# A graph network's gate layer in straight code, two pairs of edge tiles to a turn, with each kind of step done for both

## The chip, the core and the metric

The kernel runs on one core of a Trainium2 chip. Its engines are TensorE (PE; PEld is its weight load), VectorE (DVE), ScalarE (ACT), GpSimd (POOL) and SyncE (SP), each with an instruction stream of its own; they meet at semaphores. The metric is the device time of one execution in microseconds, as the median of several runs.

## What is computed

Four graph layers one after the other over 2500 nodes of 256 features and 80,000 edges sorted by target, each followed by a residual and a layer norm. The change is in the last one, the gate layer (L3):

```python
src, dst = (edge_index[0], edge_index[1])
ei = jnp.concatenate([x[src], edge_attr], axis=-1)        # 256 + 64 features
core = jnp.maximum(ei @ W1 + b1, 0.0) @ W2 + b2
gate = jax.nn.sigmoid(ei @ Wg + bg)
msg = gate * core
agg = jax.ops.segment_sum(msg, dst, num_segments=x.shape[0])
out = agg + x
```

All inputs are fp32.

## The kernel before

The 80,000 edges are 625 tiles of 128, worked on as 313 pairs (NG = 313, G = 2 tiles to a pair). The node half of both first products is multiplied once per node ahead of this stage and lies in a table `p_table` of 512 columns (256 for W1, 256 for Wg, biases included). The stage `edges_gate` then does, for a pair u:

- **indices** (ScalarE, L1724 to L1728): two columns of node numbers to `idx`. **Gathers** (GpSimd, `gather_pair`, L268): two indirect DMAs of 128 rows of 2 KB into `rows`, a ring of R = 4 pairs. **attr** (SyncE): the transposed edge attributes, also a ring of four, written to both halves of the partitions.
- **stack_up** (ScalarE) and **stack_low** (VectorE): the attributes as a rounded high part (type `FP32R`) over partitions 0 to 63, and the rest, the low part, over 64 to 127.
- **hidden** (TensorE): into the PSUM bank `p_hid`, four transposes of gathered rows (fp32) and four products of `w_high` and `w_low` with the stack (FP32R). **gates**: four such products into `p_gate`.
- **relu** (ScalarE): `p_hid` to `hidT`. **gate sum** (VectorE): `p_gate` plus gathered rows to `gsum`. **sigmoid** (ScalarE) to `gate`.
- **times_w2** (TensorE): a bias product of 512 columns (FP32R), then four products of `hidT` and `w2` in fp32, which the trace shows as eight passes, into `p_core`. **message** (VectorE): `p_core` times `gate` to `msg`.
- **split_high** (ScalarE) and **split_low** (VectorE): the message as high and low FP32R parts into rings of GRING = 24 pairs.
- **one_hots** (VectorE, L275): two 128 x 128 one-hot matrices of the targets in a window of 128 nodes. **segment** (TensorE): four FP32R products that scatter a pair into `seg`. **accumulate** (VectorE, L283, "add"): `seg` onto the window's rows of `agg`.

The scatter steps s run from 0 to STEPS - 1 = 331, 19 more than pairs, as a pair can touch more than one window. Which pair of the ring and which window a step has is only known at run time: the class `Slots` reads a word of four 5-bit slots from `slot_row`, `Windows` a word of eight steps' windows from `win_row`, into a register. In static code both read a word for every step.

`pairs(eng, slots=GRING)` gives the order: 24 pairs as straight code, then a hardware loop of 12 turns of 24 pairs, then pair 312. Within a turn, TensorE does hidden(u), gates(u), times_w2(u - 1), segment(u - 2). VectorE does stack_low(u + 1), split_low(u - 2), one_hots(u), gate sum(u), message(u - 1), add(u - 3). ScalarE does stack_up(u + 1), relu(u), indices(u + 3), sigmoid(u), split_high(u - 1). `stack`, `hidT`, `gsum`, `gate`, `msg`, the three PSUM tensors and `seg` are double; `hot` has R = 4 places. Each engine does its steps in this order; a wait holds whatever stands behind it on that engine. After the pairs the remaining segments, one-hots and adds run alone. GpSimd adds `beta` to `xs` (20 instructions, L1717) as soon as its gathers are issued. Then comes `nodes_gate`, the norm.

Of the kernel before, what the change touches and what calls it, by code (L numbers as in the profile page):

```python
# [204 lines left out]
class Windows:  # L205
# [5 lines left out]
    def __init__(self, k, eng, lag):  # L211
        self.k, self.eng, self.lag = k, eng, lag

    def __call__(self, u, j):
        place = 0 if isinstance(u, int) else j % WORD
# [9 lines left out]
class Slots:  # L225
# [5 lines left out]
    def __init__(self, k, eng, lag):  # L231
        self.k, self.eng, self.lag = k, eng, lag

    def __call__(self, u, j):
        place = 0 if isinstance(u, int) else j % SLOTS
        if place == 0:
            self.word = self.eng.value_load(self.k.slot_row[0:1, bass.DynSlice(u - self.lag, 1)], min_val=0, max_val=2 ** (SLOT * SLOTS) - 1)
        return self.eng.snap((self.word >> (SLOT * place)) & (2 ** SLOT - 1)).with_bounds(min_val=0, max_val=GRING - 1)
# [1420 lines left out]
def edges_gate(nc, k, sb, ps, sem):  # L1659
# [5 lines left out]
    with ctx:  # L1665
        def tmp(name, shape, dt=FP32):
            return ctx.enter_context(nc.sbuf_tensor(name, shape, dt))
        rows = tmp("l3_rows", [P, R, G, 2 * D])
        attr = tmp("l3_attr", [P, R, G, P])
        stack = tmp("l3_stack", [P, 2, G, P], FP32R)  # L1670
        hot = tmp("l3_hot", [P, R, G, P], FP32R)
# [22 lines left out]
        def turn(i, j):  # L1694

            return i * (GRING // R) + j // R

        with nc.Block() as block:
# [21 lines left out]
            def _(act):  # L1720
                AHEAD = 3
# [8 lines left out]
                def stack_up(u, i, j):  # L1730
                    act.wait_ge(attr_in[j % R], turn(i, j) * 32 + 32)
                    wait(act, gate_made, u - 1)
                    F(stack[:, j % 2, :, :], attr[:, j % R, :, :], ACT.Copy).then_inc(stack_high, 1)

                def split_high(u, j):
# [3 lines left out]
                    F(high[:, j % GRING, :, :], msg[:, j % 2, :, :], ACT.Copy).then_inc(high_in, 1)  # L1739
# [5 lines left out]
                stack_up(0, 0, 0)  # L1745
                for u, i, j in pairs(act, slots=GRING):
                    b = j % 2
                    if not isinstance(u, int) or u + 1 < NG:
                        stack_up(u + 1, i + (j + 1) // GRING, (j + 1) % GRING)
                    act.wait_ge(hid_made, u + 1)  # L1750
                    wait(act, core_made, u - 1)
                    F(hidT[:, b, :, :, :], p_hid[b][:, :, :].rearrange("p c (g e) -> p c g e", e=P), ACT.Relu).then_inc(hid_in, 1)
                    if not isinstance(u, int) or u + AHEAD < NG:
# [286 lines left out]
```

## Time and profile before

| | |
|---|---|
| median of 3 runs | 4310.2 us (4308.26 to 4311.28) |
| the profiled execution | 4294.0 us, of which its span is 4292.2 us |
| granted clock of TensorE over the span | 0.954 of 2.4 GHz |
| busy: PE, DVE, ACT, POOL | 86%, 69%, 40%, 58% of the span |
| gate stage, first sigmoid to last | 2961.68 to 4215.61 us |
| its last scatter | 4247.97 us |

The profile is of one execution. Times in its rows are microseconds from the span's start. L12 is line 12 of the kernel. Busy time leaves out the sequencer's own work (register, branch and semaphore instructions, which some views list with a q, as PEldq). A matmul's record is longer than its share of the array, because matmuls are pipelined: the distance from one start to the next is what it takes. "[0.68 <-ACT l_stack L1733]" is idle time ahead of an instruction and what ended it; "issue" is idle time in which the engine waited for nothing that the profile shows.

### The profile page before, as it was taken

The numbers are of one execution on the slowest core, as the hardware profiler recorded it, in microseconds if no ns is written. First come the engines' busy times: TensorE is split into PE (matmuls) and PEld (weight loads), VectorE is DVE, ScalarE is ACT, GpSimd is POOL, SyncE is SP. The second block draws the span as 40 slices with busy tenths as digits, with TensorE's granted clock in tenths as the row PEclk, the third lists the DMA queues.
The fourth block names the chain that finished last, engine by engine and source line by source line (L and its number), as shares of the span: only waits on it lengthen the run. The fifth ranks groups of instructions, "written<-read, shape, count | busy, mean of one in ns | idle before, by whom it ended". The sixth has DMA issues, their size and how long they took to land. (4 is left out here: it accounts for less than half of the span.)

```text
span 4292.2 us, 99058 instructions
## 1 busy us (share of the span) xinstructions
PE 3696.5 (86%) x19251; PEld 3121.0 (73%) x19252; DVE 2942.1 (69%) x9798; ACT 1709.9 (40%) x5137; POOL 2477.0 (58%) x2653
## 2 busy tenths in 40 slices
PE   8999999899999999776777777738999999999995
PEld 6777777677777777665556656525989888989884
DVE  5544444566666666877778777777877777777777
ACT  1111111221122121864555555564555555555552
POOL 7777777457777775007777777603444444444442
PEclk9999999999999999987999999978999999999996
DMA  8888877357777875013333333304655555555551
GB/s 252 260 249 246 244 235 234 99 164 232 233 235 235 236 232 174 1 24 99 106 106 106 106 107 106 88 1 141 172 164 164 163 156 163 163 164 164 164 163 51
DMA packets 435368, 687.09 MB, mean 160 GB/s; under 512 B 72912, under 2 KB 331179, under 8 KB 435115
## 3 DMA queue, kind: packets, MB, share of 16 engines
q0 software_dynamic: 142048, 415.74, 35.2%
q1 hardware_dynamic: 247995, 227.86, 17.2%
q10 hardware_dynamic: 45072, 41.05, 2.8%
q14 instruction: 207, 1.70, 0.1%
q8 instruction: 46, 0.75, 0.1%
HBM read 630.27 MB, written 54.08 MB: 159 GB/s over the span
## 5 line engine op out<-in xcount | busy, mean ns | idle before, releaser
L268 POOL DMA_INDIRECT l_rows<-p_table,l_idx x626 | 593.9, 949 | 665.0 <-ACT l_idx L255 562.1
L268 POOL DMA_INDIRECT l_rows<-x_table,l_idx x664 | 629.6, 948 | 261.7 <-issue 174.0
L275 DVE TENSOR_SCALAR l_hot<-iota,rel_t 128x128 f32<-128x128 f32 (+1 forms) x2664 | 676.9, 303 | 71.6 <-issue 65.1
L268 POOL DMA_INDIRECT l_rows<-h_table,l_idx x626 | 598.8, 957 | 203.1 <-issue 157.9
L268 POOL DMA_INDIRECT l_rows<-in_x,l_idx x626 | 593.3, 948 | 194.8 <-issue 189.9
L283 DVE TENSOR_TENSOR agg<-agg,l_seg 128x257 f32 (+1 forms) x1328 | 553.4, 417 | 194.8 <-issue 134.2
L1847 PE MATMUL l_p_core<-w,l_hidT 128*128 128x256 f32 x2504 | 593.6, 380 | 0.0
L1319 PE MATMUL l_seg<-l_rows,l_hot 128*128 128x257 f32 x1328 | 381.7, 413 | 207.8 <-DVE agg L283 181.4
L1847 PEld LDWEIGHTS l_p_core<-w,l_hidT 128*128 128x128 f32 x2504 | 477.2, 191 | 64.1
L536 PE MATMUL l_prod<-we,l_attr 128*128 128x256 f32 x1878 | 462.0, 383 | 4.6 <-issue 4.6
L836 PE MATMUL l_prod<-we,l_attr 128*128 128x256 f32 x1878 | 457.9, 380 | 0.0
L1319 PEld LDWEIGHTS l_seg<-l_rows,l_hot 128*128 128x128 f32 x1328 | 239.2, 200 | 274.3 <-issue 125.1
L1757 ACT ACTIVATE l_gate<-l_gsum 128x512 f32<-128x512 f32 x313 | 198.1, 633 | 575.3 <-DVE l_gsum L1797 575.3
L544 PE MATMUL l_seg<-l_rows,l_hot 128*128 x1328 | 356.0, 390 | 66.7 <-DVE l_hot L275 27.5
L536 PEld LDWEIGHTS l_prod<-we,l_attr 128*128 128x128 f32 x1878 | 359.5, 191 | 57.0 <-issue 4.9
L846 PE MATMUL l_seg<-l_msg,l_hot 128*128 x1328 | 364.5, 397 | 33.9 <-issue 18.1
L493 DVE TENSOR_TENSOR l_made<-l_prod,be 128x256 f32<-128x256 f32 x313 | 132.1, 422 | 354.7 <-DMA e_table<-l_made 284.0
L836 PEld LDWEIGHTS l_prod<-we,l_attr 128*128 128x128 f32 x1878 | 335.0, 191 | 41.0
L255 ACT ACTIVATE l_idx<-src_p 128x2 int32 (+1 forms) x628 | 123.6, 198 | 571.5 <-DVE l_msg L811 560.3
L544 PEld LDWEIGHTS l_seg<-l_rows,l_hot 128*128 128x128 f32 x1328 | 243.9, 191 | 142.1 <-issue 112.5
L846 PEld LDWEIGHTS l_seg<-l_msg,l_hot 128*128 128x128 f32 x1328 | 230.0, 189 | 143.8 <-issue 120.8
L809 DVE TENSOR_TENSOR l_msg<-l_made,l_rows 128x256 f32 (+1 forms) x313 | 134.5, 430 | 263.9 <-DMA l_rows<-h_table,l_idx 262.5
(332 smaller groups left out, 7734.6 us busy)
## 6 DMA issues: line engine op xcount, KB each, us to landing
l_attr<-in_ea SPq DMA_DIRECT2D x626, 192.0 KB, 3.4
e_table<-l_made ACTq DMA_DIRECT2D x313, 128.0 KB
l_made<-e_table SPq DMA_DIRECT2D x313, 128.0 KB
l_attr<-in_ea SPq DMA_DIRECT2D x626, 64.0 KB
l_rows<-x_table,l_idx POOLq DMA_INDIRECT x664
l_rows<-in_x,l_idx POOLq DMA_INDIRECT x626, 4.1
l_rows<-h_table,l_idx POOLq DMA_INDIRECT x626
l_rows<-p_table,l_idx POOLq DMA_INDIRECT x626
```

The costliest lines, as they stand in the source:

```text
L268: nc.gpsimd.indirect_dma_start(rows[:, j, e, :], None, table, bass.IndirectOffsetOnAxis(idx[:, j, e:e + 1], 0)).then_inc(gathered[j], 16)
L275: last = nc.vector.tensor_scalar(hot[:, j, e, :], k.iota[:, :], col(k.rel_t, s * G + e), None, ALU.is_equal)
L283: nc.vector.tensor_tensor(at(k.agg, w, width), at(k.agg, w, width), seg[:, 0:width], ALU.add).then_inc(added, 1)
L493: V.tensor_tensor(made[:, j % MADE, :], prod[j % BANKS][:, 0:D], k.be[:, :], ALU.add).then_inc(made_in, 1)
L536: last = nc.tensor.matmul(prod[j % BANKS][:, 0:D], attr[:, j, c, :], k.we[:, c, :], start=(c == 0), stop=(c == KC1 - 1))
L544: last = nc.tensor.matmul(seg[j % BANKS][:, 0:AW], hot[:, j, e, :], rows[:, bass.DynSlice(slot, 1), e, :].rearrange("p o f -> p (o f)"), s ...
L809: nc.vector.tensor_tensor(out[:, :, 0, :].rearrange("p o f -> p (o f)"), made[:, j, :], rows[:, j, 0, :], ALU.mult)
L836: last = mm(prod[j][:, 0:D], attr[:, j, c, :], k.we[:, c, :], start=False, stop=(c == KC1 - 1))
L846: last = mm(seg[j][:, 0:D], hot[:, j, e, :], msg[:, bass.DynSlice(slot, 1), e, :].rearrange("p o f -> p (o f)"), start=(e == 0), stop=(e = ...
L1319: last = mm(seg[j % 2][:, 0:AW], hot[:, j, e, :], rows[:, j, e, :], start=(e == 0), stop=(e == G - 1))
L1757: F(gate[:, b, :, :], gsum[:, b, :, :], ACT.Sigmoid).then_inc(gate_in, 1)
L1847: last = mm(p_core[b][:, e, :], hidT[:, b, c, e, :], k.w2[:, c, :], start=False, stop=(e == G - 1 and c == DC - 1))
```

## The change

ScalarE, VectorE and TensorE lose their loop: all 313 pairs are straight code. SyncE and GpSimd keep theirs. A turn is now two pairs, `first` and `first + 1`, and each kind of step is done for both: TensorE does times_w2 of the two pairs before (without the bias), the transposes of both (new function `turn_rows`, split off `hidden`), hidden of both, gates of both, segment of the pairs four and three back, and the bias products of both (new `bias`, ahead of the next turn's times_w2). VectorE does stack_low of both, then adds, messages, one-hots and low halves of the older pairs in turn, then gate sums of both; adds lag six steps. ScalarE does split_high of the two older pairs, relu of both, stack_up of the next two, sigmoid of both, and indices four pairs ahead. `hot` has 6 places. `Slots` and `Windows` read a word only each fourth and eighth step. In `hidden`, one `start` and one `stop` flag serve the whole bank.

```diff
@@ class Windows
     def __call__(self, u, j):
-        place = 0 if isinstance(u, int) else j % WORD
+        place = j % WORD
+        if isinstance(u, int):
+            place = (u - self.lag) % WORD if self.unrolled else 0
@@ class Slots
-    def __call__(self, u, j):
-        place = 0 if isinstance(u, int) else j % SLOTS
+    def __call__(self, s):
+        place = s % SLOTS
...
@@ edges_gate
+        HOTS = 6
-        hot = tmp("l3_hot", [P, R, G, P], FP32R)
+        hot = tmp("l3_hot", [P, HOTS, G, P], FP32R)
...
+        def both(first):
+
+            return [u for u in (first, first + 1) if 0 <= u < NG]
...
@@ scalar
-                AHEAD = 3
+                AHEAD = 4
...
-                stack_up(0, 0, 0)
-                for u, i, j in pairs(act, slots=GRING):
...
+                for u in range(2):
+                    stack_up(u)
+                for first in range(0, NG + 2, 2):
+                    for u in both(first - 2):
+                        split_high(u)
+                    for u in both(first):
+                        relu(u)
+                    for u in both(first + 2):
+                        stack_up(u)
+                    for u in both(first):
+                        sigmoid(u)
+                    for u in both(first + AHEAD):
+                        indices(u, u)
@@ vector
+                for first in range(0, NG + 2, 2):
+                    old = both(first - 2)
+                    for u in both(first):
+                        stack_low(u)
+                    add(first - 6)
+                    for u in old[0:1]:
+                        message(u)
+                    add(first - 5)
+                    one_hots(nc, k, first, first % HOTS, hot, hot_ready)
+                    for u in old[0:1]:
+                        split_low(u)
+                    for u in old[1:2]:
+                        message(u)
+                    one_hots(nc, k, first + 1, (first + 1) % HOTS, hot, hot_ready)
+                    for u in old[1:2]:
+                        split_low(u)
+                    for u in both(first):
+                        gate_sum(u)
+                made = first + 2
+                for s in range(made, STEPS):
+                    add(s - 6)
+                    one_hots(nc, k, s, s % HOTS, hot, hot_ready)
+                for s in range(STEPS - 6, STEPS):
+                    add(s)
@@ tensor
+                def turn_rows(u):
+
+                    pe.wait_ge(gathered[u % R], u // R * 16 * G + 16 * G)
                     wait(pe, hid_in, u - 1)
                     for c in range(DC):
-                        f = slice(c * P, (c + 1) * P)
                         for e in range(G):
-                            mm(p_hid[b][:, c, e * P:(e + 1) * P], rows[:, j % R, e, f], k.ident[:, :], is_transpose=True, start=(e == 0), stop=False)
+                            mm(p_hid[u % 2][:, c, e * P:(e + 1) * P], rows[:, u % R, e, c * P:(c + 1) * P], k.ident[:, :], is_transpose=True,
+                               start=(c == 0 and e == 0), stop=False)
+
+                def hidden(u):
+                    pe.wait_ge(stacked, u + 1)
+                    for c in range(DC):
                         for part in (w_high, w_low):
...
+                def bias(u):
+                    wait(pe, msg_ready, u - 1)
+                    mm(p_core[u % 2][:, :, :], k.ones_r[:, :], bias_hl[:, :, :], start=True, stop=False)
...
-                for u, i, j in pairs(pe, slots=GRING):
-                    hidden(u, i, j)
-                    gates(u, j)
-                    if reached(u, 1):
-                        times_w2(u - 1, (j - 1) % 2)
-                    if reached(u, 2):
-                        segment(u - 2, (j - 2) % GRING, chosen(u, j))
-                times_w2(NG - 1, (NG - 1) % 2)
-                for s in range(NG - 2, STEPS):
-                    segment(s, s, chosen(s + 2, 0))
+                for first in range(0, NG + 2, 2):
+                    for u in both(first - 2):
+                        times_w2(u)
+                    for u in both(first):
+                        turn_rows(u)
+                    for u in both(first):
+                        hidden(u)
+                    for u in both(first):
+                        gates(u)
+                    for u in both(first - 4):
+                        segment(u)
+                    for u in both(first):
+                        bias(u)
+                for s in range(first - 2, STEPS):
+                    segment(s)
```

## Rows read from the trace of the kernel before

**Rows 1.** Windows: stretch, length, busy us (instructions) per engine, clock, DMA share, GB/s
```profile
2950.00:2961.00 11.00, 2.79 (x12) 2.53 (x12) 3.72 (x9) 4.16 (x13) 6.21 (x6) 0.54 0.70 187
2961.00:3053.00 92.00, 91.92 (x599) 85.23 (x600) 74.86 (x165) 51.91 (x121) 46.58 (x50) 1.00 0.62 175
3053.00:4195.00 1142.00, 1107.24 (x7094) 1020.80 (x7094) 887.84 (x1988) 609.71 (x1420) 537.73 (x568) 0.99 0.57 164
```

**Rows 2.** One tile's instructions (l_gate), 3053 to 4195 us: ns min/median/max, first and last start
```profile
L1757 ACT ACTIVATE l_gate<-l_gsum x284: 629/632/640, 3052.4 to 4191.7; 128x512 f32<-128x512 f32 x142
```

**Rows 3.** Timeline, ScalarE: start us, length us, instruction [idle before <-releaser]
```profile
2968.60 0.63 ACT L1757 ACTIVATE l_gate<-l_gsum 128x512 f32<-128x512 f32 x1 [1.67 <-DVE l_gsum L1797]
...
3141.13 0.63 ACT L1757 ACTIVATE l_gate<-l_gsum 128x512 f32<-128x512 f32 x1 [1.67 <-DVE l_gsum L1797]
...
3149.59 0.63 ACT L1757 ACTIVATE l_gate<-l_gsum 128x512 f32<-128x512 f32 x1 [5.89 <-DVE l_gsum L1797]
...
4110.20 0.63 ACT L1757 ACTIVATE l_gate<-l_gsum 128x512 f32<-128x512 f32 x1 [1.67 <-DVE l_gsum L1797]
...
4118.86 0.63 ACT L1757 ACTIVATE l_gate<-l_gsum 128x512 f32<-128x512 f32 x1 [6.16 <-DVE l_gsum L1797]
```

**Rows 4.** Waits, 3000 to 4190 us: us in total, times, longest us
```profile
DVE l_stack L1769 <- issue: 43.1, 11, 4.2
```

**Rows 5.** Timeline, TensorE, one pair
```profile
3503.80 1.89 PE L1847 MATMUL l_p_core<-w,l_hidT 128*128 128x256 f32 x8
3505.34 0.47 PE L1859 MATMUL l_seg<-l_high,l_hot 128*128 x1
3505.64 0.28 PE L1859 MATMUL l_seg<-l_low,l_hot 128*128 x1
...
3506.00 0.38 PE L1828 MATMUL l_p_hid<-ident,l_rows 128*128 128x128 f32 x2
...
3506.33 0.28 PE L1830 MATMUL l_p_hid<-l_stack,l_w_low 128*128 128x256 f32 x1
...
3507.38 0.40 PE L1844 MATMUL l_p_core<-l_bias,ones_r 128*128 128x512 f32 x1
```

**Rows 6.** Timeline, VectorE, one pair
```profile
3505.73 0.69 DVE L1776 TENSOR_TENSOR l_msg<-l_p_core,l_gate 128x512 f32<-128x512 f32 x1
3506.34 0.41 DVE L283 TENSOR_TENSOR agg<-agg,l_seg 128x256 f32 x1
3507.42 0.42 DVE L1769 TENSOR_TENSOR l_stack<-l_attr,l_stack 64x256 fp32r<-64x256 f32 x1 [0.68 <-ACT l_stack L1733]
3507.88 0.69 DVE L1781 TENSOR_TENSOR l_low<-l_msg,l_high 128x512 fp32r<-128x512 f32 x1
3508.48 0.52 DVE L275 TENSOR_SCALAR l_hot<-iota,rel_t 128x128 fp32r<-128x128 f32 x2
3508.93 0.68 DVE L1797 TENSOR_TENSOR l_gsum<-l_p_gate,l_rows 128x512 f32<-128x512 f32 x1
```

**Rows 7.** Timeline, GpSimd, its first gather of a loop turn
```profile
3520.24 0.94 POOL L268 DMA_INDIRECT l_rows<-p_table,l_idx  x1 [1.67 <-ACT l_idx L255]
```

**Rows 8.** One line's instructions (one-hots), 4195 to 4219 us
```profile
L275 DVE TENSOR_SCALAR l_hot<-iota,rel_t x8: 281/708/2054, 4198.3 to 4214.3; 128x128 fp32r<-128x128 f32 x8
```

**Rows 9.** Timeline, GpSimd and TensorE, the stage's start
```profile
2955.86 0.94 POOL L268 DMA_INDIRECT l_rows<-p_table,l_idx  x1 [0.30 <-issue]
...
2961.08 0.44 PE L1828 MATMUL l_p_hid<-ident,l_rows 128*128 128x128 f32 x2 [0.58 <-DMA l_rows<-p_table,l_idx]
```

**Rows 10.** Timeline, TensorE, scatters at the stage's end
```profile
4222.62 0.58 PE L1859 MATMUL l_seg<-l_high,l_hot 128*128 x1
...
4223.94 0.58 PE L1859 MATMUL l_seg<-l_high,l_hot 128*128 x1
```

**Rows 11.** One line's instructions (words of slots), 4219 to 4250 us
```profile
L237 PEldq TENSOR_LOAD <-slot_row x20: 295/300/310, 4220.2 to 4246.1; - x20
```

**Rows 12.** One line's instructions (gathers), 2951 to 4201 us
```profile
L268 POOL DMA_INDIRECT l_rows<-p_table,l_idx x626: 940/945/1459, 2951.6 to 4199.8; - x157
```

More of the change, by code:

```diff
@@ L1692, in edges_gate @@
              "core_made", "msg_ready", "high_in", "low_in", "summed", "added"))
-        def turn(i, j):
-            return i * (GRING // R) + j // R
+        def both(first):
+            return [u for u in (first, first + 1) if 0 <= u < NG]
         with nc.Block() as block:
@@ L1775, in message, with split_low, gate_sum, add @@
                     wait(dve, low_in, u - 1)
-                    V.tensor_tensor(msg[:, b, :, :], p_core[b][:, :, :], gate[:, b, :, :], ALU.mult).then_inc(msg_ready, 1)
-                def split_low(u, j):
+                    V.tensor_tensor(msg[:, u % 2, :, :], p_core[u % 2][:, :, :], gate[:, u % 2, :, :], ALU.mult).then_inc(msg_ready, 1)
+                def split_low(u):
                     dve.wait_ge(high_in, u + 1)
-                    V.tensor_tensor(low[:, j % GRING, :, :], msg[:, j % 2, :, :], high[:, j % GRING, :, :].bitcast(FP32), ALU.subtract).then_inc(low_in, 1)
+                    V.tensor_tensor(low[:, u % GRING, :, :], msg[:, u % 2, :, :], high[:, u % GRING, :, :].bitcast(FP32), ALU.subtract).then_inc(low_in, 1)
+                def gate_sum(u):
+                    dve.wait_ge(gate_made, u + 1)
+                    wait(dve, gate_in, u - 1)
+                    V.tensor_tensor(gsum[:, u % 2, :, :], p_gate[u % 2][:, :, :], rows[:, u % R, :, D:2 * D], ALU.add).then_inc(gsum_in, 1)
+                def add(s):
+                    if 0 <= s < STEPS:
+                        accumulate(nc, k, dve, s, there(s, 0), seg[s % 2], D, summed, added)
                 split.on_vector(nc, dve)
@@ L1785, in _ @@
                 V.tensor_tensor(w_low[:, :], k.we3[:, :], w_high[:, :].bitcast(FP32), ALU.subtract).then_inc(w_low_in, 1)
-                stack_low(0, 0)
-                for u, i, j in pairs(dve, slots=GRING):
-                    b = j % 2
-                    if not isinstance(u, int) or u + 1 < NG:
-                        stack_low(u + 1, j + 1)
-                    if reached(u, 2):
-                        split_low(u - 2, (j - 2) % GRING)
-                    one_hots(nc, k, u, j % R, hot, hot_ready)
-                    dve.wait_ge(gate_made, u + 1)
-                    wait(dve, gate_in, u - 1)
-                    V.tensor_tensor(gsum[:, b, :, :], p_gate[b][:, :, :], rows[:, j % R, :, D:2 * D], ALU.add).then_inc(gsum_in, 1)
-                    if reached(u, 1):
-                        message(u - 1, 1 - b)
-                    if reached(u, 3):
-                        accumulate(nc, k, dve, u - 3, there(u, j), seg[1 - b], D, summed, added)
@@ L1802, in _ @@
-                message(NG - 1, (NG - 1) % 2)
-                split_low(NG - 2, NG - 2)
-                split_low(NG - 1, NG - 1)
-                for s in range(NG, STEPS):
-                    one_hots(nc, k, s, s % R, hot, hot_ready)
-                    accumulate(nc, k, dve, s - 3, there(s, 0), seg[(s - 3) % 2], D, summed, added)
-                for s in range(STEPS - 3, STEPS):
-                    accumulate(nc, k, dve, s, there(s + 3, 0), seg[s % 2], D, summed, added)
+                for first in range(0, NG + 2, 2):
[16 more added lines that the diff above has]
+                        gate_sum(u)
```

78 lines of the change are left out of this document (32 added, 46 removed).

## The prediction

> **What bounds the kernel now.** I read the page first, for the stages, then the gate stage's windows, its loop turns, one pair of tiles on each engine, and last its start and end. In the windows [rows 1] the reader is to see that TensorE is busy 91.92 of 92 us in the first 24 pairs, which stand ahead of the loop, and 1107 of 1142 us in the looped part, at full clock in both: this stage is TensorE's. The sigmoids of ScalarE, one to a pair, count the pairs [rows 2]: 284 of them from 3052.4 to 4191.7 us, so 283 steps in 1139.3 us, 4.026 us each. Before the loop it goes faster: from the sigmoid at 2968.60 (the third pair) to the one at 3052.4, 22 steps take 83.8 us, 3.81 each [rows 2, 3]. The difference is mostly the loop's turn: the step from 3141.13 to 3149.59 is 8.46 us and the last such, 4110.20 to 4118.86, is 8.66 [rows 3]; there are eleven in the stretch, 96 us apart, 8.65 us on average. At each VectorE stands still for up to 4.2 us with nothing to wait for ("issue"), eleven times, 43.1 us in all [rows 4].
>
> Is the 3.81 the array's own? In one pair [rows 5] the 8 passes of times_w2 begin at 3503.80; two scatter products later it is 3505.64, 1.84 us. The passes stand (1.89 - 0.38) / 7 = 0.216 us apart and a 256-column product of the rounded type takes 0.118 (3505.64 to 3506.00 is three of them, 0.36): 8 x 0.216 + 0.118 = 1.85. So going from the four-byte product to the rounded one costs nothing, although the first scatter product starts at 3505.34 and the next only 0.30 us later. From 3506.00, two transposes and w_high reach 3506.33: 2 x 0.108 + 0.118. The sum for a pair is 8 x 0.216 + 4 x 0.108 + 12 x 0.118 + 0.237 (the bias, 3507.38 to the next pass at 3507.62) = 3.81 us. The array has no gap that an order could close.
>
> Beside it runs a second chain of nearly the same length [rows 6]: VectorE starts a message at 3505.73, the add 0.61 later, then stands 0.68 us for ScalarE's copy of the next stack, which is queued there behind the high half of that message; stack, then low 0.46 later, hots 0.60, gate sum 0.45, and the next message some 0.62 after it: 3.82 us round, without the array in it. That is why the looped pairs creep at 3.83 to 3.84 rather than 3.81: (1139.3 - 11 x 8.65) / 272 = 3.84.
>
> **Part 1: the loop goes on ScalarE, VectorE and TensorE.** The program becomes straight code there; SP and GpSimd keep their loops of 24 pairs. If every step of the stretch costs the array's 3.81, it takes 283 x 3.81 = 1078.2 us instead of 1139.3: **61.1 us less**, of which 11 x (8.65 - 3.81) = 53.2 are the turns. The first 24 pairs are the row for straight code: 3.81 without a stall. SP's and GpSimd's loops turn as before. GpSimd's loop turns at pair 144, whose first gather at 3520.24 was released by ScalarE's indices after 1.67 us of idle time like any other [rows 7]; so I cost its turn at nothing; without that cover it would be at most a turn's 4.8 us less the 2 us in which it is idle in a turn of two pairs, twelve times, 34 us.
>
> The five steps after 4191.7 take 23.9 us (last sigmoid 4215.6) against 5 x 3.81 = 19.1. Part of this stays: GpSimd's twenty additions of beta run there and stretch VectorE's one-hots from 281 ns to a median of 708 and once to 2054 [rows 8]. I give 3 of the 4.8 us to these, so **1.9 us less**.
>
> **Part 2: two pairs to a turn, by kind.** TensorE does the same products: 2 x 3.81 = 7.62 us a turn. With 0 where times_w2 of the first old pair starts, it goes: w2 to 3.45, transposes to 4.32, hidden to 5.26, gates to 6.20, scatters of the pairs four and three back to 7.14, bias to 7.62. What it waits for:
> - The message of the first old pair starts at 1.73 + 0.2 (a result is told some 0.2 us after the last start) = 1.93. VectorE then does add 0.42, hots 0.45, low 0.60, message 0.61, hots 0.45, and stands about 0.3 us for ScalarE's second high half (0.63 us, as long as a sigmoid [rows 3], begun when the message ends); low to 6.0, which is when gates are told (5.73 + 0.2). Two gate sums, two stacks, one add: 6.0 + 2 x 0.63 + 2 x 0.46 + 0.42 = 8.6. The next message can start at 7.62 + 1.93 = 9.55. VectorE has **0.9 us to spare in 7.62**, where now it has none in the chain.
> - ScalarE: high halves to 5.3, two relus to 6.3 (needed at 7.62 and 9.35), two stacks to 6.9, two sigmoids to 8.1 (needed at 9.55), two indices to 8.5. The second relu is queued behind the high halves and the stacks behind the relus; nobody waits for either before 9.35.
> - The scatters want low halves a turn old and adds from 1.0 and 3.0 us: met. Six one-hot buffers instead of four carry the longer distance.
>
> So I take nothing for part 2 beyond letting the array run at 3.81, already counted. Its bounds are -0.02 x 313 = -6 us and the rivals below.
>
> **Part 3: the start.** The first transposes wait for gathers. The gather that starts at 2955.86 is the last of the second pair, and its transposes start at 2961.08 [rows 9]. Until then TensorE now does the whole first pair's hidden and gates; after the change it can only transpose the first pair, because the order is transposes of both, hidden of both. That moves 4 + 4 products of 0.118 us behind the wait, 1.0 us, and likely at half clock: the granted clock was 0.54 between 2950 and 2961 [rows 1], while the records after 2961.08 are at full speed because the engine had just worked. Between 1 us (clock up) and 7 us (six us of work at half speed); I take **3.5 us more**.
>
> **Part 4: the end.** 21 scatters follow the last message. Their steps are some 1.35 us (4222.62 to 4223.94 is one, 1.32 [rows 10]), three times the products' 0.47: TensorE's sequencer is the limit. In each it reads a word of slots from SBUF, 300 ns, 20 times [rows 11]. The new Slots reads one word per four steps even in straight code, so 15 of 20 reads go: 4.5 us; VectorE's words go likewise (one per eight), with VectorE at 0.9 us a step. The last pair's drain is shorter as two scatters stand behind w2 instead of one: 1 us. **5.5 us less**, between 0 (another wait fills the place) and 10 (VectorE's 0.9 becomes the pace).
>
> **Sum:** -61.1 - 1.9 + 3.5 - 5.5 = -65 us. The profiled execution took 4294.0 us, so 4229; the median of the runs shown is 4310.2, 16 us above that execution, and I apply the difference to it: **4245 us**. The case's own range is 4238 to 4256.
>
> **Rivals.**
> *Gathers come too late (slower).* Now two gathers are asked for in each pair; after, the indices of two pairs come at 8.1 us, four gathers follow from about 9.1, each 0.94 us with 0.30 between [rows 9], the fourth starts at 12.8 and its rows are wanted at 2 x 7.62 + 3.45 + 0.43 = 19.1. The ring of four row buffers allows no earlier request. The chain is closed: gate sum, sigmoids, indices, gathers, landing L, transposes, hidden, gates, gate sum two turns on: 8.9 + L us for 15.24. It binds from L = 6.4 and makes the kernel slower than now from L = 7.3. At the start, with six gathers in a row, I read L up to 5.2 (2955.86 to 2961.08, [rows 9]). At L = 8.0 a turn is 8.45 us, 156 x 0.83 = 130 us more than forecast: 4375. For it speaks that four gathers now run beside VectorE's one-hots and low halves; against it that the transfer engines are busy 0.57 of the time [rows 1]. Chance 0.05.
> The Trainium skill, SBUF — State Buffer, section "SBUF: two separate sides", says that GpSimd can't write gather descriptors while VectorE runs an operation in its two-port mode. It is a rule against this change, since four gathers in a row fall beside such operations, and by it the time would be this rival's. The trace speaks for little of it: of the stage's 626 gathers half take up to 945 ns, the least 940 [rows 12], though some begin beside one-hots now.
>
> *One of VectorE's or ScalarE's waits is longer than I have.* The 0.9 us goes and a turn becomes 8.0: 156 x 0.35 = 55 us back, 4300. Each hand-over in my chain would have to cost 0.1 us more. Chance 0.10 for some of it (4256 to 4301), 0.03 for more.
>
> *Grouping by kind saves array time.* If the 0.30 us from the first scatter product to the second [rows 5] held a cost of changing type, 0.30 - 0.118 = 0.18 us, then three changes a pair (to the scatter, and from transposes to w_high twice) become one a turn: 0.18 x 2.5 x 313 = 141 us more, 4104. The sums of spacings above leave no room for it. Chance 0.04.
>
> *The loop's turn isn't the jump but something in code that also happens in straight code.* Then the 53 us stay in part: 4290 to 4310. The first 24 pairs have none. Chance 0.05, and half of it counts as no change.
>
> **How the numbers follow.** Forecast 0.73. Range 4234 to 4275: it leaves out some 0.2 (the upper part of the waits, the gathers, the grouping). A measurement of this kernel tells about 0.2% (9 us) from no change. Faster 0.89, same 0.03, slower 0.08.
>
> **What would show it.** Right: no step of 8.6 us between sigmoids, pairs of pairs 7.62 apart, TensorE without idle time, VectorE idle before message, scatter steps of 1.1 us at the end. Wrong: TensorE idle before transposes, released by a gather; or idle before times_w2, released by ScalarE; or "issue" gaps anywhere in the straight code.

## The result and the profile after

The changed kernel takes 4245.9 us (median of four runs, 4242.33 to 4252.27) against 4309.7 in the same comparison: 0.9854 of the time, 95% interval 0.9836 to 0.9871. The forecast was 4245. Its profiled execution took 4242.33 us with a span of 4240.6. The total was met; the parts below show that this was partly luck.

The windows of the changed kernel (columns as in [rows 1]):

```profile
2950.00:2970.00 20.00, 8.13 (x36) 7.39 (x37) 5.80 (x14) 6.95 (x18) 7.79 (x8) 0.66 0.56 158
3060.00:4140.00 1080.00, 1080.00 (x7052) 1001.89 (x7051) 872.36 (x1975) 581.30 (x1411) 564.49 (x564) 1.00 0.61 173
```

Its sigmoids, as in [rows 2], then the one-hots of the last pairs, as in [rows 8], and the words of slots read at the end, as in [rows 11] (ns min/median/max, first and last start):

```profile
L1752 ACT ACTIVATE l_gate<-l_gsum x313: 612/617/631, 2969.3 to 4168.2; 128x512 f32<-128x512 f32 x157
```

```profile
L277 DVE TENSOR_SCALAR l_hot<-iota,rel_t x8: 272/698/2037, 4150.5 to 4166.3; 128x128 fp32r<-128x128 f32 x8
```

```profile
L239 PEldq TENSOR_LOAD <-slot_row x5: 299/302/303, 4173.0 to 4192.2; - x5
```

TensorE is busy 1080 of 1080 us where [rows 1] had 1107 of 1142. All 313 sigmoids lie between 2969.3 and 4168.2; a turn of two pairs takes 7.66 us (median), and from the second to the one before pair 308 none takes longer than 7.67. The one-hots at the end are stretched as before, and 5 words are read there instead of 20.

The waits of the gate stage, 2950 to 4200 us (us in total, times, longest):

```profile
ACT l_high L1742 <- DVE l_msg L1786: 554.7, 312, 3.1
POOL l_rows L270 <- ACT l_idx L257: 428.1, 156, 9.8
DVE l_msg L1786 <- PE l_p_core L1868: 171.5, 155, 2.7
...
DVE l_low L1791 <- ACT l_high L1742: 48.3, 157, 0.3
...
PE l_p_hid L1843 <- DMA l_rows<-p_table,l_idx: 13.3, 3, 11.0
```

The 43.1 us of "issue" in [rows 4] are gone. VectorE now stands before the first message of each turn (171.5 us in 155 waits, 1.1 each) and before the second low half, for the high half (48.3 in 157, 0.3 each): the two places that the forecast named, with 0.9 and 0.3. TensorE waits for gathered rows at the start only. One turn of VectorE:

```profile
3222.69 0.69 DVE L1786 TENSOR_TENSOR l_msg<-l_p_core,l_gate 128x512 f32<-128x512 f32 x1 [1.10 <-PE l_p_core L1868]
3223.30 0.41 DVE L285 TENSOR_TENSOR agg<-agg,l_seg 128x256 f32 x1
3223.62 0.55 DVE L277 TENSOR_SCALAR l_hot<-iota,rel_t 128x128 fp32r<-128x128 f32 x2
3224.08 0.69 DVE L1791 TENSOR_TENSOR l_low<-l_msg,l_high 128x512 fp32r<-128x512 f32 x1
3224.69 0.68 DVE L1786 TENSOR_TENSOR l_msg<-l_p_core,l_gate 128x512 f32<-128x512 f32 x1
3225.29 0.47 DVE L277 TENSOR_SCALAR l_hot<-iota,rel_t 128x128 fp32r<-128x128 f32 x2
3226.07 0.69 DVE L1791 TENSOR_TENSOR l_low<-l_msg,l_high 128x512 fp32r<-128x512 f32 x1 [0.31 <-ACT l_high L1742]
```

**A ruler for the rest.** The first gather of the gate stage starts anywhere between 2951 and 2973 us in the fourteen profiles of this case, though nothing ahead of it was changed. So the versions are compared by their time from the first gather to the end of the span, and by its parts, each the difference of two starts in the trace: *start* (first gather to the first pass of times_w2), *main* (to the first pass of pair 304), *last* (to the last pass of all), *end* (to the last add). The norm behind it takes 43.6 us in every one. The last column is the share of full clock that TensorE was granted in the part *end* (1.00 is 2.4 GHz, 0.50 is 1.2 GHz). Each row is one profile. All times in us:

| version | first gather | to the end | start | main | last | end | clock in the end |
|---|---|---|---|---|---|---|---|
| before | 2951.6 | 1340.6 | 11.2 | 1219.3 | 35.6 | 31.0 | 0.55 |
| before, again (b_again) | 2973.4 | 1341.7 | 11.2 | 1220.5 | 35.5 | 31.0 | 0.60 |
| changed | 2954.1 | 1286.5 | 14.0 | 1164.3 | 38.2 | 26.5 | 0.63 |
| changed, again (a_again) | 2966.6 | 1282.3 | 13.3 | 1164.6 | 36.1 | 24.6 | 0.93 |
| old order, straight (u_old_order) | 2953.5 | 1279.8 | 11.0 | 1160.0 | 34.4 | 30.9 | 0.59 |
| the same with words (w_old_words) | 2953.9 | 1274.5 | 11.4 | 1161.0 | 33.2 | 25.3 | 0.87 |
| the same, beta spread (best_old) | 2962.7 | 1276.9 | 11.0 | 1165.6 | 30.7 | 26.1 | 0.74 |
| changed, beta spread (s_beta) | 2963.5 | 1276.7 | 13.9 | 1164.4 | 30.5 | 24.2 | 1.00 |
| changed, first turn in old order (f_start) | 2970.4 | 1285.3 | 11.1 | 1165.9 | 37.1 | 27.6 | 0.62 |
| changed, halves apart (g_halves) | 2971.0 | 1285.8 | 13.2 | 1166.0 | 36.2 | 26.8 | 0.68 |
| changed, a read per step (r_reads) | 2963.8 | 1300.5 | 14.0 | 1174.9 | 36.9 | 31.1 | 0.55 |
| changed, 3 more one-hots (v_plus3) | 2970.6 | 1288.7 | 14.0 | 1166.4 | 37.5 | 27.3 | 0.61 |
| changed, 7 more (v_plus7) | 2963.0 | 1310.6 | 13.5 | 1184.4 | 41.3 | 27.8 | 0.50 |
| old order, 1 more a pair (o_plus1) | 2969.7 | 1333.8 | 11.4 | 1209.1 | 38.7 | 30.9 | 0.56 |

In the two kernels that were profiled twice the main part repeats within 1.2 us, the last pairs and the end within 2.1. From the first gather the change brings 54 to 59 us. The two medians are 64 us apart; the other 5 to 10 us are not from the gate stage.

The end has a scatter of its own, and it goes with the last column. With a word of slots read for every scatter it takes 30.9 to 31.1 us (before, b_again, u_old_order, r_reads, o_plus1). With a word for four it takes from 27.8 us, at a granted clock of 0.50, down to 24.2 at 1.00.

### The profile page after: what moved, and what is told of

The parts are those of the page before. It is cut to its first block and busy times, and to the rows that moved or that the text cites. A ratio compares the mean times of both kernels' runs of the same rounds, so it can differ in the third digit from the quotient of the medians.

```text
span 4240.6 us, 96760 instructions
## 1 busy us (share of the span) xinstructions
PE 3681.9 (87%) x19251; PEld 3109.3 (73%) x19252; DVE 2938.7 (69%) x9798; ACT 1683.8 (40%) x5135; POOL 2516.6 (59%) x2653
## 5 line engine op out<-in xcount | busy, mean ns | idle before, releaser
L270 POOL DMA_INDIRECT l_rows<-p_table,l_idx x626 | 626.3, 1000 | 580.4 <-ACT l_idx L257 428.1
L1868 PE MATMUL l_p_core<-w,l_hidT 128*128 128x256 f32 x2504 | 568.3, 380 | 2.3 <-ACT l_hidT L1747 2.3
L1742 ACT ACTIVATE l_high<-l_msg 128x512 fp32r<-128x512 f32 x313 | 197.7, 631 | 554.8 <-DVE l_msg L1786 554.7
L257 ACT ACTIVATE l_idx<-src_p 128x2 int32<-128x2 int32 (+1 forms) x626 | 107.5, 196 | 577.3 <-DVE l_msg L813 566.0
L1786 DVE TENSOR_TENSOR l_msg<-l_p_core,l_gate 128x512 f32<-128x512 f32 x313 | 215.3, 688 | 172.5 <-PE l_p_core L1868 171.5
```

The lines of the kernel that those rows point to most:

```text
L270: nc.gpsimd.indirect_dma_start(rows[:, j, e, :], None, table, bass.IndirectOffsetOnAxis(idx[:, j, e:e + 1], 0)).then_inc(gathered[j], 16)
L1742: F(high[:, u % GRING, :, :], msg[:, u % 2, :, :], ACT.Copy).then_inc(high_in, 1)
L1786: V.tensor_tensor(msg[:, u % 2, :, :], p_core[u % 2][:, :, :], gate[:, u % 2, :, :], ALU.mult).then_inc(msg_ready, 1)
L1868: last = mm(p_core[u % 2][:, e, :], hidT[:, u % 2, c, e, :], k.w2[:, c, :], start=False, stop=(e == G - 1 and c == DC - 1))
```

## The experiments

### The kernel before, again

> The kernel before, unchanged, for a second profiled execution. The forecast was made against an execution of 4294.0 us whose other runs had a median of 4310.2, and took the 16 us between them as an offset that stays. If that execution was simply a fast one, its runs scatter and this profile can lie anywhere between 4294 and 4312; if a profiled execution is always below its other runs by 16 us, this one is at 4294 again. In either case: loop turns of 8.4 to 8.9 us between sigmoids, and the pairs between them 3.83 to 3.84 us apart.

Its profiled execution had a span of 4315.1 us; ten runs had a median of 4310.5 (4301.7 to 4316.9). So the 16 us between the first profile of before and its other runs were no offset that belongs to profiling. From the first gather the two profiles agree to 1.1 us, and their first gathers start 22 us apart: the difference lies in the stages ahead of the gate. The loop turns are 8.4 to 9.3 us, one of them longer than expected, and the pairs between them 3.84 us apart.

### The loop alone

```diff
-                for u, i, j in pairs(act, slots=GRING):
+                for u, i, j in pairs(act, slots=GRING, static=NG // GRING):
...   (the same on VectorE and TensorE; without a turn left, pairs() writes no loop)
```

> Part 1 alone: the kernel before with ScalarE's, VectorE's and TensorE's loops of the gate stage written out, order, buffers and reads of slots and windows unchanged. Theory (the turns are the loop's own): no step between sigmoids over 5 us in the stretch that was looped, 11 x 4.8 = 53 us less, and the pairs stay at 3.83 to 3.84 us because the chain through VectorE and ScalarE stays; start and end as before: 4255 to 4258 us. Rival 1 (the jump is something that also happens in straight code): steps of 8 us stay, 4290 to 4310. Rival 2 (the grouping by kind brought a large part of what the change gained): over 4265.

Measured: 4251.1 us against 4309.9, ratio 0.9873 (0.985 to 0.9897), and 1279.8 from the first gather. Its window (columns as in [rows 1]), its sigmoids, and VectorE's wait from 3060 to 4120 us:

```profile
3053.00:4120.00 1067.00, 1067.00 (x6993) 995.68 (x6992) 895.34 (x1958) 599.30 (x1397) 531.19 (x560) 1.00 0.62 173
```

```profile
L1759 ACT ACTIVATE l_gate<-l_gsum x313: 630/633/636, 2963.5 to 4158.0; 128x512 f32<-128x512 f32 x157
```

```profile
DVE l_stack L1771 <- ACT l_stack L1735: 100.2, 264, 0.4
```

TensorE is busy for the whole window. From the third pair to pair 309 no sigmoid stands over 3.9 us behind the one before. This one part brings 61 to 62 us from the first gather, more than the whole change (54 to 59): rival 1 and rival 2 fall. The theory was 4 us short, because the pairs go at 3.817 us (7.633 for two), not at the 3.83 to 3.84 of the looped code.

### A change of type

```diff
+                        for part in (w_high, w_low):     # back inside the loop over c, behind its two transposes
+                            last = mm(p_hid[u % 2][:, c, :], ...
...
-                    for u in both(first):
-                        turn_rows(u)
                     for u in both(first):
                         hidden(u)
```

> The changed kernel with TensorE's grouping partly undone: each pair's transposes and rounded products by half again (two transposes, w_high, w_low, twice), so 4 changes a turn from four-byte transposes to rounded products where the changed kernel has 1. Theory (a change of type costs nothing): within 3 us of the changed kernel's 4245.9, perhaps 1 us less since the first pair's products no longer stand behind the second pair's gathers. Rival (each costs up to 0.18 us): 3 x 0.18 x 157 = 85 us more, 4330.

1285.8 us from the first gather, in the main part 1.4 to 1.7 us more than the changed kernel: if the three more changes a turn cost all of it, that is 1.5 us in some 152 turns, or 7.673 against 7.66 us a turn, 3 to 4 ns each. The rival's 85 us are refuted; the forecast's sums of spacings from [rows 5] had read this rightly. (The run's median, 4254.7, is above the changed kernel's; its first gather came 17 us later.)

### The words of slots and windows

```diff
-            place = (u - self.lag) % WORD if self.unrolled else 0     # Windows
+            place = 0
...
-        place = s % SLOTS                                             # Slots
+        place = 0
```

> The changed kernel with one word of slots read by TensorE for each scatter and one word of windows by VectorE for each add, as before. Theory (in the main part the sequencers run ahead of their engines and the reads are hidden, at the end TensorE's sequencer is the limit): 15 x 0.30 = 4.5 us more, all of it behind the last message, 4250; turns of two pairs stay 7.66 us. Rival 1 (the reads cost in the main part as well): 235 more reads of 0.3 us, up to 70 us more. Rival 2 (the end is VectorE's or someone else's): no difference, 4246.

4264.9 us; 1300.5 from the first gather. The end takes 31.1 us instead of 24.6 to 26.5, and as long as in the kernel before (31.0), so the reads are what paced it, as forecast. Not all of the difference is theirs alone: v_plus7 has the words too and takes 27.8 us at a granted clock of 0.50, where this run had 0.55, so 3.3 us remain when the clock is no better; the rest comes with a higher granted clock. The main part takes 10 us more as well, which the theory denied and rival 1 had, with a bound of 70. The same reads cost nothing in the old order (1160.0 with one per step, 1161.0 with one per four). TensorE in one turn of this run:

```profile
3610.17 0.28 PE L1880 MATMUL l_seg<-l_high,l_hot 128*128 x1
...
3610.29 0.28 PE L1880 MATMUL l_seg<-l_low,l_hot 128*128 x1
...
3610.49 0.38 PE L1880 MATMUL l_seg<-l_high,l_hot 128*128 x1
```

Its reads in that stretch:

```profile
L239 PEldq TENSOR_LOAD <-slot_row x2: 301/303/305, 3607.8 to 3609.4; - x2
```

The second pair's word is read at 3609.4, its first scatter product starts at 3610.49, 0.20 us behind the product before it instead of 0.12. In the old order a read starts 2.80 us ahead of its products (median of 278). So the sequencer runs ahead of the array, and where the read stands in the order decides how much is left of it: in the old order each scatter comes right behind eight passes of 0.216 us, by kind behind sixteen to twenty products of 0.12, and there a read of 0.30 us plus the register work and waits behind it (the weights of the product at 3610.49 are loaded 1.05 us after the read starts) no longer hides.

### The old order with the words

```diff
-                there = Windows(k, dve, 3)
+                there = Windows(k, dve, 3, True)
...
-                        segment(u - 2, (j - 2) % GRING, chosen(u, j))
+                        segment(u - 2, (j - 2) % GRING, chosen(u - 2))
```

> Part 1 with the changed kernel's reads: the old order in straight code, TensorE reading one word of slots per four scatters and VectorE one word of windows per eight adds. The time of the gate stage is taken from its first gather to the end, since the stages ahead of it vary: 1279.8 us for the old order in straight code with a read per step, 1286.5 for the changed kernel. Theory (grouping two pairs by kind costs some 3 us at the start, 4 in the pace and 3 in the last pairs, and gives nothing; the words give 4.4 at the end): 1275 to 1276 us from the first gather, pairs 3.81 to 3.82 apart, and the kernel 10 us ahead of the changed one, 4240 in runs like the others. Rival (the words need the grouping, or the old order leaves the tail bound by VectorE): 1279 to 1280.

1274.5 us from the first gather, as the theory had it (1275 to 1276): 8 to 12 less than the changed kernel, with neither its order nor its six one-hot buffers. The end took 25.3 us, at a granted clock of 0.87. In runs: 4234.4 against 4302.4, ratio 0.9846 (0.9827 to 0.9865). The interval overlaps the changed kernel's, so the whole times don't tell the two apart; the parts of the stage do.

### Beta, twice

```diff
-                for u, i, j in pairs(pool, slots=GRING):
+                for u, i, j in pairs(pool, slots=GRING, static=2):
...
+                    if isinstance(u, int) and u % 2 == 1 and 0 <= u // 2 - 3 < W:
+                        w = u // 2 - 3
+                        nc.gpsimd.tensor_tensor(k.xs[:, w, 0:D], ...
-                for w in range(W):
-                    nc.gpsimd.tensor_tensor(k.xs[:, w, 0:D], ...
```

> The changed kernel with GpSimd's twenty additions of beta spread over its first 48 pairs, one behind the gathers of every second pair, instead of all behind the last gathers. In the changed kernel the turns at pairs 308 and 310 take 12.5 and 8.9 us, 6.1 us over two turns of 7.66. Theory (these additions hold VectorE up for all of it): both turns 7.7 to 7.8, first gather to end 6 us less, 1280 to 1281; the turns with one addition at most 0.1 us longer, since VectorE has 1.1 us to spare. Rival 1 (it is the end of the table of indices or the draining itself): the two turns stay, 1286. Rival 2 (the additions cost as much wherever they are): 20 turns longer by 0.3 us, 1286 too.

In the changed kernel: 1276.7 us from the first gather, 6 to 10 less, where 1280 to 1281 was expected; the last pairs 30.5 instead of 36.1 to 38.2; the main part unchanged at 1164.4. So the additions' whole cost was in the last pairs, and among pairs where VectorE has time to spare it is nothing. The one-hots of the last turns, this run's against the 272/698/2037 above:

```profile
L277 DVE TENSOR_SCALAR l_hot<-iota,rel_t x12: 278/282/352, 4152.3 to 4169.4; 128x128 fp32r<-128x128 f32 x12
```

> The old order in straight code with the words of slots and windows, and GpSimd's additions of beta spread over its first 48 pairs. Without the additions moved it took 1274.5 us from the first gather to the end; moving them gave the changed kernel 9.8. Theory (their cost is contention with VectorE at the end, whatever the order): 6 to 9 us less than 1274.5, 1266 to 1268, and some 18 us ahead of the changed kernel. Rival (the old order has no time to spare on VectorE, so each of twenty additions holds it up wherever it stands): 20 pairs longer by 0.2 to 0.3 us, 1271 to 1275.

In the old order the same move gains nothing: 1276.9 us against 1274.5 without it, one profile each. The last pairs gain 2.5 us, but the main part grows by 4.6, 0.23 for each addition. Sigmoids of four pairs, an addition beside the first and the third, then VectorE's low stack beside one and without one:

```profile
3002.91 0.63 ACT L1762 ACTIVATE l_gate<-l_gsum 128x512 f32<-128x512 f32 x1 [1.67 <-DVE l_gsum L1802]
3006.92 0.63 ACT L1762 ACTIVATE l_gate<-l_gsum 128x512 f32<-128x512 f32 x1 [1.88 <-DVE l_gsum L1802]
3010.71 0.63 ACT L1762 ACTIVATE l_gate<-l_gsum 128x512 f32<-128x512 f32 x1 [1.67 <-DVE l_gsum L1802]
3014.78 0.63 ACT L1762 ACTIVATE l_gate<-l_gsum 128x512 f32<-128x512 f32 x1 [1.87 <-DVE l_gsum L1802]
```

```profile
3004.50 0.67 DVE L1774 TENSOR_TENSOR l_stack<-l_attr,l_stack 64x256 fp32r<-64x256 f32 x1 [0.68 <-ACT l_stack L1738]
...
3008.49 0.42 DVE L1774 TENSOR_TENSOR l_stack<-l_attr,l_stack 64x256 fp32r<-64x256 f32 x1 [0.68 <-ACT l_stack L1738]
```

The steps are 4.01, 3.79 and 4.07 us: the low stack takes 0.25 us longer beside the addition and all of it reaches the array. The rival had this right, with 0.2 to 0.3 us for each addition; the total came out 2 us above its range. So this isn't the version to keep.

### The start

```diff
+                    if first == 0:
+                        for u in both(0):
+                            turn_rows(u)
+                            hidden(u)
+                            gates(u)
...   (the three grouped loops only where first > 0)
```

> The changed kernel with the first turn of TensorE in the old order: transposes, rounded products and gates of pair 0, then those of pair 1. Theory (the order by kind puts pair 0's sixteen rounded products behind pair 1's gathers, and at the lower clock): the first pass of times_w2 11.2 us after the first gather instead of 13.96, first gather to end 2 to 3 us less, 1284. Rival (the start is hidden behind the gathers of pairs 2 and 3): no difference at the end, since the second turn waits for them.

TensorE at the start of the changed kernel, then of this run:

```profile
2960.24 1.09 PE L1843 MATMUL l_p_hid<-ident,l_rows 128*128 128x128 f32 x4 [11.03 <-DMA l_rows<-p_table,l_idx]
2962.96 1.12 PE L1843 MATMUL l_p_hid<-ident,l_rows 128*128 128x128 f32 x4 [1.64 <-DMA l_rows<-p_table,l_idx]
2963.73 0.56 PE L1850 MATMUL l_p_hid<-l_stack,l_w_high 128*128 128x256 f32 x1
...
2966.86 0.41 PE L1857 MATMUL l_p_gate<-l_w_high,l_stack 128*128 128x256 f32 x1
2967.07 0.41 PE L1857 MATMUL l_p_gate<-l_w_low,l_stack 128*128 128x256 f32 x1
...
2968.03 3.62 PE L1868 MATMUL l_p_core<-w,l_hidT 128*128 128x256 f32 x16
```

```profile
2979.47 0.83 PE L1843 MATMUL l_p_hid<-ident,l_rows 128*128 128x128 f32 x4
...
2980.85 0.28 PE L1857 MATMUL l_p_gate<-l_w_high,l_stack 128*128 128x256 f32 x1
2980.97 0.28 PE L1857 MATMUL l_p_gate<-l_w_low,l_stack 128*128 128x256 f32 x1
...
2981.55 1.68 PE L1868 MATMUL l_p_core<-w,l_hidT 128*128 128x256 f32 x7
```

By kind, pair 0's rounded products stand behind pair 1's gathers, and all sixteen run 0.21 us apart, at 1.2 GHz, behind an idle 1.64 us (granted clock 0.51 from 2963 to 2968 us). In the old order the engine works on pair 0 meanwhile and pair 1's are 0.12 apart, at 2.4 GHz. The full clock comes 13.8 us after the first gather by kind, 9.5 in this run and in the kernel before. The start falls from 14.0 to 11.1 us, as expected. Of this 0.5 us are lost again in the next pairs, and once, at pair 272, this run had TensorE wait 0.85 us for a gather. From the first gather it is 1285.3, between the changed kernel's two profiles (1286.5 and 1282.3), so the 2 to 3 us expected in the total are not shown.

### How much VectorE has to spare

```diff
                     add(first - 6)
+                    for n in range(3 if len(old) == 2 else 0):
+                        V.tensor_scalar(spare[:, n, :], k.iota[:, :], col(k.rel_t, first * G), None, ALU.is_equal)
                     for u in old[0:1]:
                         message(u)
```

> The changed kernel with three more one-hots a turn on VectorE ahead of the first message, into a buffer that nobody reads: 3 x 0.22 = 0.66 us. Theory (VectorE has 1.1 us to spare in a turn of two pairs): turns stay 7.66 us, VectorE's idle time before the message falls from 1.1 to 0.4 us, 1286 to 1287 us from the first gather. Rival (the idle time before the message is only the shadow of another wait, and nothing is spare): turns longer by up to 0.66 us, up to 100 us more.

> The changed kernel with seven more one-hots a turn on VectorE, four ahead of the first message and three ahead of the second: 7 x 0.22 = 1.54 us, where three cost 2 us in all. Theory (VectorE has 1.1 us to spare in 7.66): turns of 7.66 + 0.44 = 8.1 us, 157 x 0.44 = 69 us more, 1355 from the first gather, VectorE's idle time before the message gone and TensorE idle ahead of its gates or of times_w2 instead. Rival (the buffers between the engines take up more than that): turns under 7.8, less than 20 us more.

Waits of the changed kernel, with three and with seven more one-hots a turn (four there, three ahead of the second message), 3060 to 4120 us each:

```profile
DVE l_msg L1786 <- PE l_p_core L1868: 152.8, 139, 1.1
```

```profile
DVE l_msg L1787 <- PE l_p_core L1871: 68.1, 138, 0.5
```

```profile
PEld l_p_core L1873 <- ACT l_hidT L1748: 31.4, 106, 0.5
PEld l_p_hid L1848 <- DMA l_rows<-p_table,l_idx: 5.0, 6, 1.9
```

Three: VectorE's idle time falls from 1.10 to 0.49 us a turn, 0.20 for each, and the turn stays (7.673 against 7.66, 2 us in all): the time was free. Seven: the idle time is gone, TensorE waits for relus, and the turn is 7.80. The main part grows by 20 us and the total by 24 to 28; the theory had 69, the rival less than 20, so the size is the rival's rather than the theory's (0.14 us a turn, not 0.44). Of some 1.4 us added 1.3 were absorbed, so the room is nearer 1.3 than 1.1. Where the other 0.2 comes from stays open; the second group stands where VectorE would wait 0.3 us for ScalarE later.

```diff
+                    if reached(u, 3):
+                        V.tensor_scalar(spare[:, :], k.iota[:, :], col(k.rel_t, u * G), None, ALU.is_equal)
                     if reached(u, 1):
                         message(u - 1, 1 - b)
```

> The old order in straight code (a read per step) with one more one-hot a pair on VectorE ahead of the message: 0.22 us. Theory of the forecast (in the old order the chain through VectorE and ScalarE, 3.82 us, is as long as the array's pair, with nothing to spare): pairs of 3.82 + 0.22 = 4.04 us, 313 x 0.22 = 69 us more, 1349 from the first gather. Rival (part of the chain, such as the 0.22 us in which VectorE reads the window or the wait for ScalarE's copy, gives way): pairs stay under 3.85, less than 10 us more, and the order by kind was not needed to free VectorE.

1333.8 us from the first gather, 54 more than the old order without it, where the theory had 69 and the rival less than 10; two pairs take 7.96 us instead of 7.63, 0.165 a pair of the 0.20 to 0.22 added. So the chain through VectorE and ScalarE that the forecast read from [rows 6] is real: it has 0.04 to 0.05 us of room in 3.82, where the order by kind has 0.6 a pair. This is so although the old order in straight code shows VectorE idle 0.4 us a pair, waiting for ScalarE's stack (the line above): that wait is a link of the chain, and idle time inside a chain is no room.

### The changed kernel, again

> The changed kernel again, beside the version above on the same chip. From its first gather to the end 1286 to 1287 us, as in its first profile; the whole 4242 to 4262, as its first gather starts anywhere between 2951 and 2973 us in the profiles so far. If the gate stage itself scatters, its time from the first gather differs by more than 2 us from 1286.5.

4251.1 us against 4301.1, ratio 0.9876 (0.9858 to 0.9894); best_old beside it 4241.5, 0.9859 (0.9838 to 0.988). 1282.3 us from the first gather: the main part is the same to 0.3 us, the last pairs and the end are 2 us shorter each. The granted clock differs there: from pair 304 to the last pass of times_w2 it was down for 3.4 us of this run and 7.9 of the first, and in the end it was 0.93 here and 0.63 there. Why it fell differently in two runs of one kernel no run shows; it bounds what can be read off a single profile.

## Why the forecast was right, and where it wasn't

**Part 1, the loop:** 63 us forecast with the last pairs, 61 to 62 measured by the loop's removal alone. The turns were the loop's own, and straight code alone let the array run at its own pace, 3.817 us a pair, not 3.81.

**Part 2, by kind:** "So I take nothing for part 2 beyond letting the array run at 3.81, already counted" is the step that failed. Removing the loop alone leaves 1160.0 for the main part, the whole change 1164.3 and 1164.6: 4.3 to 4.6 us more. The term is the rounded product. In the second half of a turn by kind they start 0.1200 us apart (means over 137 turns, the same from the second gate product to the last scatter product), in the old order 0.1179 (gate products, 276 pairs):

```profile
3226.87 0.28 PE L1857 MATMUL l_p_gate<-l_w_low,l_stack 128*128 128x256 f32 x1
3226.99 0.28 PE L1880 MATMUL l_seg<-l_high,l_hot 128*128 x1
3227.11 0.28 PE L1880 MATMUL l_seg<-l_low,l_hot 128*128 x1
3227.23 0.28 PE L1880 MATMUL l_seg<-l_high,l_hot 128*128 x1
```

Fifteen such distances times 0.002 us are 0.03, the difference between a turn's 7.66 and 7.633, and in 152 turns 4 to 5 us. With three more one-hots on VectorE they alternate between 0.1175 and 0.1242 and the turn is 7.673, so 0.120 is no fixed figure of the product. What sets it was not tried; that the sequencer has less lead there is shown only for the reads. That changing type costs next to nothing (3 to 4 ns at most) was right, and so was where VectorE and ScalarE would wait.

**The last pairs:** "I give 3 of the 4.8 us to these" fits the old order and not the new one. From pair 304 on the changed kernel takes 36.1 to 38.2 us and 30.5 with the additions moved, the kernel before 35.5, the old order in straight code 33.2 to 34.4 and 30.7 with them moved. The additions cost 6 to 8 us by kind, 2.5 to 3.7 in the straight old order. So instead of 1.9 us less the last pairs took 0.6 to 2.6 more.

**Part 3, the start:** 3.5 us forecast, 2.1 to 2.8 measured, by the mechanism named.

**Part 4, the end:** 5.5 us forecast, 4.5 to 6.4 measured. With the reads put back the end is as long as before (31.1 against 31.0), so the 1 us given to the shorter drain has no place in it. Of the rest 3.3 us are the words at an equally low clock; what goes beyond that came with the clock that these executions were granted, which the forecast did not have.

**The sum:** -65 us forecast, -54 to -59 measured from the first gather. To take it off the median of the runs, 4310.2, and not off the one fast execution was right, as b_again shows: that execution was fast ahead of the gate. But 54 to 59 us off 4310 are 4251 to 4256, inside the range and not 4245. That the median came out at 4245.9 is luck: the first comparison has 64 us between the medians, the second of the same two kernels 50.

**The creep of looped pairs** (3.84 us) was put down to VectorE's chain. The chain has 0.05 us of room in straight code and the pairs go at 3.817 there, so the reason is wrong or incomplete; what the loop adds to each pair stays open.

**The rivals.** Gathers didn't come late: in the changed kernel TensorE waited for them at the start only, so landings stayed under the 6.4 us from which, by the forecast's working, they would have held it. But the third gather of each four is longer (GpSimd's timeline):

```profile
3221.93 0.94 POOL L270 DMA_INDIRECT l_rows<-p_table,l_idx  x1 [2.75 <-ACT l_idx L257]
3223.17 0.94 POOL L270 DMA_INDIRECT l_rows<-p_table,l_idx  x1 [0.30 <-issue]
3224.42 1.16 POOL L270 DMA_INDIRECT l_rows<-p_table,l_idx  x1 [0.30 <-issue]
3225.89 0.94 POOL L270 DMA_INDIRECT l_rows<-p_table,l_idx  x1 [0.30 <-issue]
```

It starts at 3224.42, inside the low half that VectorE starts at 3224.08 (0.69 us), and is 0.22 us longer. So is the third of every four: 140 in a row have a median of 1.16 us, the others 0.94 to 0.95. In the run with seven more one-hots the low half lies elsewhere and the third gather has a median of 0.97. The earlier in a low half a gather starts, the longer it is: 1.38 us at 0.13 us into it (before), 1.32, 1.23 and 1.16 at 0.19, 0.27 and 0.35 (changed), 1.05 and 0.98 at 0.46 and 0.53 (r_reads). The start and the excess over 0.946 add up to 0.55 to 0.57 each time (medians of 2 to 135 gathers), so the gather goes on when the low half is nearly done. The Trainium skill, SBUF — State Buffer, section "SBUF: two separate sides", says that VectorE's operation holds the port pair that it shares with GpSimd for its whole length, in a two-port mode or with two inputs in SBUF against a GpSimd operation that reads SBUF. The trace agrees: the low half has both inputs in SBUF, and the gather reads its indices from there. The forecast had a rival of 4375 us beside that section; its size the trace does not bear out: a gather loses what is left of the low half, 0.22 us in a turn in which GpSimd has 2.7 to spare.

The other rivals (a longer wait, time saved by grouping, jumps in straight code) had nothing in the traces.

## What to carry to other kernels

Split a change that does two things before crediting the sum: here writing the loop out and reading words gained 66 to 67 us from the first gather, and the reordering gave 8 to 12 of them back, although it did free VectorE. Room on an engine that isn't the bound is worth something only if something needs it; in this kernel the additions of beta did, and nothing else. Compare stages from their own first instruction, because executions of one kernel differed by up to 22 us ahead of the stage that was changed, and look at the granted clock in each part before crediting a difference of 1 or 2 us.

## What the runs showed of the hardware that I had not expected

- **VectorE on SBUF alone against GpSimd.** While GpSimd adds beta in the last pairs, VectorE's low halves and one-hots, which read SBUF alone, are stretched, and messages, gate sums and adds, which read PSUM, are not. Groups of the changed kernel from 4147 to 4172 us (busy us, mean ns):

```profile
L277 DVE TENSOR_SCALAR l_hot<-iota,rel_t 128x128 fp32r<-128x128 f32 x8 | 6.4, 833 | 0.0
L1791 DVE TENSOR_TENSOR l_low<-l_msg,l_high 128x512 fp32r<-128x512 f32 x4 | 5.5, 1384 | 0.3 <-ACT l_high L1742 0.3
...
L1786 DVE TENSOR_TENSOR l_msg<-l_p_core,l_gate 128x512 f32<-128x512 f32 x5 | 3.4, 684 | 3.8 <-PE l_p_core L1868 3.8
...
L1796 DVE TENSOR_TENSOR l_gsum<-l_p_gate,l_rows 128x512 f32<-128x512 f32 x4 | 2.6, 680 | 0.0
L285 DVE TENSOR_TENSOR agg<-agg,l_seg 128x256 f32 x6 | 2.5, 416 | 0.1
```

- A register read of 0.30 us on TensorE's sequencer was free behind eight passes of 0.216 us and cost 0.05 us on average behind a run of sixteen to twenty products of 0.12: the same reads, another place in the order, 10 us.
- The granted clock falls in the end of the stage, but not by the same measure in each run. In the changed kernel scatter products start 0.21 us apart at first (4172.99, 4173.21, 4173.42), at 1.2 GHz, with idle times of 0.1 to 0.6 us between steps, and 0.12 us apart from 4190.0 on, at 2.4 GHz. Its second run was at 1.2 GHz for 3.4 us of the end only, and with beta moved the clock never fell.
